# A token-major v projection fused with gate and router logits in the first stage of an attention and MoE layer

**Profile.** The page is one execution under the profiler, slowest core; times in us unless marked ns, Lnnn a source line. Parts: engine busy times, 40 slices in busy tenths (PEclk is TensorE's granted clock), DMA queues, the critical chain, the costliest instruction groups (busy, mean ns, idle before and its releaser), DMA issues. The chain is left out here.

```text
span 4303.0 us, 96676 instructions
## 1 busy us (share of the span) xinstructions
PE 3772.2 (88%) x24596; PEld 2145.5 (50%) x24916; DVE 2593.9 (60%) x7568; ACT 2283.3 (53%) x4381; POOL 1497.8 (35%) x3256
## 2 busy tenths in 40 slices
PE   8999358998998998998999999988959999999943
PEld 6666124444444444444444444444436666666632
DVE  3333756887887887887887888877722222222233
ACT  2222146777877777777877777777821122112200
POOL 2222133444444444444444444434411111111056
PEclk9889588999999999999999999999979999999976
DMA  5454294444444443444444443344455454444466
GB/s 169 157 166 156 62 61 115 121 115 109 123 121 109 115 122 106 116 123 110 119 120 114 113 124 108 112 112 108 110 130 157 144 152 139 146 149 146 138 200 206
DMA packets 505303, 551.45 MB, mean 128 GB/s; under 512 B 109008, under 2 KB 400912, under 8 KB 505040
## 3 DMA queue, kind: packets, MB, share of 16 engines
q1 hardware_dynamic: 488464, 514.66, 44.1%
q0 software_dynamic: 16576, 34.17, 3.0%
HBM read 329.20 MB, written 187.92 MB: 120 GB/s over the span
## 5 line engine op out<-in xcount | busy, mean ns | idle before, releaser
L1191 ACT ACTIVATE b_pr<-b_scores 128x512 f32<-128x512 f32 (+1 forms) x2816 | 1495.6, 593 | 286.3 <-PE b_scores L1120 169.7
L1239 DVE TENSOR_REDUCE b_bm<-b_ring 128x32 f32<-128x512 f32 (+3 forms) x2560 | 1424.0, 604 | 207.3 <-PE b_ring L1080 180.2
L1080 PE MATMUL b_ring<-b_k,b_q 96*128 96x512 bf16 (+3 forms) x2560 | 836.1, 361 | 144.7 <-DVE b_bm L1239 121.1
L1141 PE MATMUL b_acc_sel<-b_pr,b_vh 128*32 128x512 f32 (+3 forms) x5120 | 763.3, 557 | 0.0
L1120 PE MATMUL b_scores<-b_qx,b_k 128*128 128x512 bf16 (+3 forms) x2336 | 707.8, 353 | 4.0 <-ACT b_pr L1191 2.0
L1612 ACT ACTIVATE c_hT<-c_bank,c_b 128x512 f32<-128x512 f32 x256 | 175.9, 687 | 726.1 <-PE c_bank L1581 726.1
L1320 POOL TENSOR_SCALAR b_aug<-b_rep 128x192 bf16<-128x192 f32 (+3 forms) x256 | 364.1, 1422 | 390.4 <-DVE b_rep L1263 381.4
L1080 PEld LDWEIGHTS b_ring<-b_k,b_q 96*128 96x128 bf16 x2560 | 230.1, 98 | 536.8 <-DVE b_bm L1239 307.4
L1581 PE MATMUL c_bank<-c_xT,c_w 128*128 128x512 f32 x1024 | 450.2, 598 | 9.4 <-DVE c_xT L1620 9.3
L1591 PE MATMUL c_bank<-c_w,c_hT 128*128 128x256 f32 x2048 | 450.6, 381 | 0.0
L1591 PEld LDWEIGHTS c_bank<-c_w,c_hT 128*128 128x128 f32 x2048 | 387.2, 190 | 55.1
(11 more groups left out here) (174 smaller groups left out, 4901.9 us busy)
## 6 DMA issues: line engine op xcount, KB each, us to landing
b_qx<-qp_d SPq DMA_DIRECT2D x448, 192.0 KB, 3.1
accS_d<-b_accS_s SPq DMA_DIRECT2D x192, 256.0 KB
accB_d<-b_accB_s SPq DMA_DIRECT2D x256, 128.0 KB
b_qx<-b_stage SPq DMA_DIRECT2D x960, 32.0 KB, 1.8
c_ac<-accS_d SPq DMA_DIRECT2D x104, 256.0 KB
qp_d<-a_qpart SPq DMA_DIRECT2D x192, 128.0 KB
kp_d<-a_kpart SPq DMA_DIRECT2D x192, 128.0 KB
b_q<-qp_d SPq DMA_DIRECT2D x256, 96.0 KB, 2.0
```

Of the source, the lines that this page charges most:

```text
L1080: i = pe.matmul(out[:, 0:n], Q[p][0:QK, q0 + r * P:q0 + (r + 1) * P], K[p][0:QK, kk * CH:kk * CH + n], start=True, stop=not edge)
L1141: i = pe.matmul(out, VH[p][:, j, :], pr, start=value_starts(c)[g, kind, j, q], stop=False, tile_position=(0, col), skip_group_check=True)
L1191: act.activation(PR[gpar][:, at:at + wd], S[slot_of(v)][:, 0:wd], ACT.Exp).then_inc(exp_ok, 1)
L1239: dve.tensor_reduce(bm[par][:, r, 32 * kk:32 * kk + n // G], out[:, 0:n].rearrange("p (n g) -> p n g", g=G), AX.X, ALU.max).then_inc(reduc ...
```

**Old kernel.**

| What | Value |
|---|---|
| Time, median of 3 runs | 4314.47 us (4312.63 to 4319.37) |
| The profiled execution's own time, and its span | 4304.87 us, 4303.0 us |
| Busy over the span: PE, DVE, ACT, POOL | 88%, 60%, 53%, 35% |
| 0 to 230 us (phase A): PE, DVE, ACT, POOL | 212.22, 84.62, 50.70, 58.44 us |
| 0 to 230 us: DMA share, GB/s | 0.51, 158 |
| Last store of compressed keys issued | 440 us |

**Computes.**

```python
xn = layernorm(x)
q, k, v = (split_heads(xn @ W) for W in (Wq, Wk, Wv))
k_c = k.reshape(B, H, T // G, G * D) @ Wck          # compressed blocks
v_c = v.reshape(B, H, T // G, G * D) @ Wcv
out_c = attend(q, k_c, v_c); out_s = attend(q, top 4 blocks); out_l = attend(q, window of 32)
gates = softmax(q.mean(axis=1) @ Wg + bg)           # mean over the heads
att = (gates[..., 0:1] * out_c + gates[..., 1:2] * out_s + gates[..., 2:3] * out_l) @ Wo
logits = xn @ wg                                    # router: 8 experts, top 2
out = x + att + moe(xn, softmax(logits))
```

**Change tried.** v is made token by token: per 128 tokens one matmul of two passes gives 256 columns of v, 3 gate logits and 8 router logits. For the gate, Wq times Wg (Wg once for each head) is formed once at the start, by turning Wq. ScalarE and VectorE copy logits and v out of banks 6 and 7 in turn, GpSimd copies v into V, whose layout becomes token tile, head, feature, and TensorE turns the copy of v back to feature-major for the compression. ScalarE's copy of q to f32 goes. The diff, cut:

```diff
-        W = {n: sb(f"a_w{n}", [P, 2, DM]) for n in "qkv"}
+        W = {n: sb(f"a_w{n}", [P, 2, DM]) for n in "qk"}
+        WVG = sb("a_wvg", [P, 2, VG])          # VG = DM + 3 + E
+        WqT = sb("a_wqT", [P, 2, DM])
+        VS = [sb(f"a_vs{i}", [P, 4, DM]) for i in range(2)]
...
+        def put_v(eng, copy, who, b, cc, t):
+            full = bank[6 + t % 2]
+            eng.wait_ge(v_full, b * 16 + 4 * cc + t + 1)
+            copy(big["GL"][:, bass.ds(b * NT + 4 * cc + t, 1), :], full[:, DM:VG].unsqueeze(1))
+            eng.wait_ge(vs_free, b * 4 + cc + 1)
+            copy(VS[cc % 2][:, t, :], full[:, 0:DM]).then_inc(v_ok[who], 1)
...
# SyncE: WG's 8 loads go ahead of the second load of x
+            for h in range(8):
+                sp.dma_start(WG[D * h:D * h + D, :], d["Wg"]).then_inc(const_in, 16)
...
# GpSimd, each chunk, behind the pieces of q and k
+                    for who in "AD":
+                        pool.wait_ge(v_ok[who], b * 8 + 2 * cc + 3)
+                    land(pool, landed["P"])
+                    pool.tensor_copy(big["V"][:, 4 * cc:4 * cc + 4, bass.ds(b * H, H), :],
+                                     VS[p][:, :, :].rearrange("p t (h e) -> p t h e", h=H)).then_inc(vs_free, 1)
...
# ScalarE, each chunk
-                        if n == "q":
-                            act.copy(qT[:, f, :], full[:, :])
-                        else:
+                        if n == "k":
                             act.copy(kT[:, f, cc * CH:(cc + 1) * CH], full[:, :])
...
+                    for t in (0, 2):
+                        put_v(act, act.copy, "A", b, cc, t)
...
-                    put_v(act.copy, d_v(b, cc, 0), ring_bank("vt0", cc, last)).then_inc(freed["A"], 1)
+                    act.copy(vT[:, 0, cc * CH:(cc + 1) * CH], ring_bank("vt0", cc, last)[:, :]).then_inc(freed["A"], 1)
# VectorE likewise: put_v for t = 1 and 3, vT's second half; its copies of gate and router logits go
...
# TensorE, each chunk
-                    for m, (n, f) in enumerate((n, f) for n in "qkv" for f in range(2)):
+                    for m, (n, f) in enumerate((n, f) for n in "qk" for f in range(2)):
...
+                    for t in range(4):
+                        pe.wait_ge(v_ok["AD"[t % 2]], b * 8 + 2 * cc + t // 2 + 1)
+                        for k in range(2):
+                            i = pe.matmul(bank[6 + t % 2][:, 0:VG], xnT[p][:, k, t * P:(t + 1) * P], WVG[:, k, :],
+                                          start=(k == 0), stop=(k == 1))
+                        i.then_inc(v_full, 1)
...
-                    for t in range(4):
-                        for f in range(2):
-                            pe.matmul(out[:, 11 * t:11 * t + 3], qT[:, f, t * P:(t + 1) * P], WG[:, :], ...)
-                        for k in range(2):
-                            i = pe.matmul(out[:, 11 * t + 3:11 * t + 11], xnT[p][:, k, t * P:(t + 1) * P],
-                                          WR[:, k, :], start=False, stop=(k == 1), skip_group_check=True)
-                    i.then_inc(ring_full, 1)
...
+                    for who in "AD":
+                        pe.wait_ge(v_ok[who], b * 8 + 2 * cc + 3)
+                    for f in range(2):
+                        ring_wait(b, f"vt{f}", cc, last)
+                        out = ring_bank(f"vt{f}", cc, last)
+                        for t in range(4):
+                            i = pe.transpose(out[:, t * P:(t + 1) * P], VS[cc % 2][:, t, f * P:(f + 1) * P], ident[:, :])
                         i.then_inc(ring_full, 1)
# ahead of the compression: wait for the copies of the fourth chunk's turned v
+                at = units(last).index(("vt1", 3)) + 1
+                pe.wait_ge(freed["A"], freed_count(b, "A", at, last))
+                pe.wait_ge(freed["D"], freed_count(b, "D", at, last))
...
# TensorE, once, ahead of the first chunk
+            for f in range(2):
+                for k in range(2):
+                    i = pe.transpose(bank[2][:, f * DM + k * P:f * DM + (k + 1) * P], W["q"][:, k, f * P:(f + 1) * P], ident[:, :])
+            i.then_inc(wqT_full, 1)
+            pe.wait_ge(wqT_ok, 1)
+            for k in range(2):
+                for f in range(2):
+                    i = pe.matmul(bank[3][:, 3 * k:3 * k + 3], WqT[:, f, k * P:(k + 1) * P], WG[:, :], ...)
+            i.then_inc(wqg_full, 1)
...
# third stage, GpSimd
-                pool.tensor_copy(VH[r // NC % 2][:, :, 0:D].unsqueeze(1),
-                                 V[:, bass.ds(w * HEADS_W + r // NC, 1), :, :]).then_inc(vh_ok, 1)
+                pool.tensor_copy(VH[r // NC % 2][:, :, 0:D].unsqueeze(2),
+                                 V[:, :, bass.ds(w * HEADS_W + r // NC, 1), :]).then_inc(vh_ok, 1)
```

More of the change, by code:

```diff
@@ L47 @@
 E, KTOP, HID = 8, 2, 1024
+VG = DM + 3 + E
 N = B * T
@@ L323, in phase_a @@
         WG = sb("a_wgate", [P, 3])
-        WR = sb("a_wrouter", [P, 2, E])
         eps = sb("a_eps", [P, 1])
@@ L332, in phase_a @@
         rstd = sb("a_rstd", [P, 4])
-        qT = sb("a_qT", [P, 2, CH])
         kT = sb("a_kT", [P, 2, T])
@@ L343, in phase_a @@
         diag_in = sem("a_diag_in")
+        wqT_full, wqT_ok, wqg_full, wqg_ok = sem("a_wqT_full"), sem("a_wqT_ok"), sem("a_wqg_full"), sem("a_wqg_ok")
+        v_full, vs_free = sem("a_v_full"), sem("a_vs_free")
+        v_ok = {"A": sem("a_v_ok_act"), "D": sem("a_v_ok_dve")}
         zeroed = sem("a_zeroed")
@@ L358, in phase_a @@
         rest_ok = sem("a_rest_ok")
-        vT_ok = sem("a_vT_ok")
         second_ok = sem("a_second_ok")
@@ L363, in phase_a @@
         vcT_ok = sem("a_vcT_ok")
-        owner = {"xT0": "A", "xT1": "D", "gr": "D", "vt0": "A", "vt1": "D", "kcvc": "D", "vcT": "D"}
+        owner = {"xT0": "A", "xT1": "D", "vt0": "A", "vt1": "D", "kcvc": "D", "vcT": "D"}
         def units(last):
@@ L374, in units @@
                     out += [("xT0", cc + 1), ("xT1", cc + 1)]
-                out += [("gr", cc), ("vt0", cc), ("vt1", cc)]
+                out += [("vt0", cc), ("vt1", cc)]
             return out + [("kcvc", 0), ("vcT", 0)]
@@ L424, in _ @@
             sp.dma_start(ident[:, :], d["ident_f"]).then_inc(const_in, 16)
-            for n in "qkv":
+            for n in "qk":
                 sp.dma_start(W[n][:, :, :], d["W" + n].rearrange("(k p) n -> p k n", p=P)).then_inc(const_in, 16)
-            sp.dma_start(WR[:, :, :], d["wg"].rearrange("(k p) n -> p k n", p=P)).then_inc(const_in, 16)
+            sp.dma_start(WVG[:, :, 0:DM], d["Wv"].rearrange("(k p) n -> p k n", p=P)).then_inc(const_in, 16)
+            sp.dma_start(WVG[:, :, DM + 3:VG], d["wg"].rearrange("(k p) n -> p k n", p=P)).then_inc(const_in, 16)
+            for h in range(8):
+                sp.dma_start(WG[D * h:D * h + D, :], d["Wg"]).then_inc(const_in, 16)
             load(0, 1)
@@ L431, in _ @@
                 rows = slice(D * h, D * h + D)
-                sp.dma_start(WG[rows, :], d["Wg"]).then_inc(diag_in, 16)
                 sp.dma_start(WCK[rows, :, rows], d["Wck"].rearrange("(g d) o -> d g o", d=D)).then_inc(diag_in, 16)
@@ L464, in _ @@
             pool.sem_inc(third_ok, 1)
+            pool.sem_inc(vs_free, 2)
             with pool.Fori(0, B) as b:
@@ L491, in _ @@
             act.sem_inc(std_ok, 1)
+            act.sem_inc(v_ok["A"], 1)
             act.wait_ge(zeroed, 3)
@@ L506, in batch @@
                     for m, (n, f) in enumerate((n, f) for n in "qk" for f in range(2)):
-                        act.wait_ge(proj, b * 24 + 6 * cc + m + 1)
+                        act.wait_ge(proj, b * 16 + 4 * cc + m + 1)
                         full = bank[2 + m]
-                        if n == "q":
-                            act.copy(qT[:, f, :], full[:, :])
-                        else:
+                        if n == "k":
                             act.copy(kT[:, f, cc * CH:(cc + 1) * CH], full[:, :])
@@ L528, in _ @@
             deviation(0)
+            act.wait_ge(wqT_full, 1)
+            act.copy(WqT[:, 0, :], bank[2][:, 0:DM])
+            act.copy(WqT[:, 1, :], bank[2][:, DM:2 * DM]).then_inc(wqT_ok, 1)
             act.wait_ge(ring_full, 1)
@@ L543, in _ @@
             dve.sem_inc(rest_ok, 1)
-            dve.sem_inc(vT_ok, 1)
+            dve.sem_inc(v_ok["D"], 1)
             def normalise(b, cc):
@@ L577, in batch @@
                                                  part[n][p][:, 0, f, :], ALU.mult, ALU.subtract).then_inc(rest_ok, 1)
-                    for f in range(2):
-                        dve.wait_ge(proj, b * 24 + 6 * cc + 5 + f)
-                        dve.tensor_copy(vT[:, f, cc * CH:(cc + 1) * CH], bank[6 + f][:, :]).then_inc(vT_ok, 1)
+                    for t in (1, 3):
+                        put_v(dve, dve.tensor_copy, "D", b, cc, t)
                     if ahead:
@@ L583, in batch @@
                         dve.tensor_copy(xnT[1 - p][:, 1, :], ring_bank("xT1", cc + 1, last)[:, :]).then_inc(freed["D"], 1)
[L584 to L587, removed]
```

(33 more changed lines are left out.)

**Outcome.** Change in run time: -0.32%.

The changed kernel takes 4302.9 us (median of 11 runs, 4290.72 to 4310.11), the kernel before 4314.78 us beside it (11 runs, 4309.75 to 4321.24). The ratio is 0.9968 with a 95% interval of 0.9958 to 0.9978, so the change is worth 9 to 18 us, about 0.3%. 4288 us within 4264 to 4305 had been forecast: the direction and the range hold, the gain is about half of the forecast one.

What follows compares the result with a forecast made beforehand. The nearly full store queue was taken to bound the first stage; batch savings of 7, 3, 4 and 12 us, plus two or three from shorter waits, less 2.5, made about 26 us: 4288 us forecast, range 4264 to 4305.

Steps and rivals of the forecast that it cites:

- TensorE would get some 78 us shorter: First stage: router and gate matmuls, 80.2 us, go; v projection goes from 57.5 to near 59 us.
- The 80.2 us counted for the gate and router matmuls: First stage, TensorE: 41.2 + 39.0 us of matmuls that the change takes away, 5.0 us a chunk.
- the store queue would swallow most of it: First stage, SyncE: a chunk's 24 stores take about 20 us to issue, against TensorE's chunk of about 14 us.
- an earlier compression could win only the queue's 38.1 us of idle time: First stage: queue idle ahead of the compressed keys' stores, 38.1 us in four waits, bounds the gain.
- the sum, about 26 us: First stage: savings of 7, 3, 4 and 12 us, two or three more from shorter waits, less 2.5 us.
- The count: Second chunk's stores to compressed keys' stores: landing 2, copies, v matmuls and turning 9, compression 28.4, pieces 3; about 42.5 us.
- the two or three us that were to come from shorter waits for pieces: First stage: two or three us more saved because waits for pieces get shorter.
- The longer start: Ahead of the first chunk: the new weight product costs 2.5 us.
- the new layout of V and GpSimd's extra copy would lie off the path: Stages behind the first: GpSimd's extra copy of v and V's new layout lie off the path.
- The way to a slower kernel: Queue swallows the whole saving; attention's strided value copies and longer start cost some 15 us: 4330 us; slower, chance 0.05.

**Why the gain was about half of what was forecast.**

The main cause of the measured outcome is shown: the stores of the q and k pieces, in the form that they have, hold the first stage. SyncE's queue issues them, and there it is full: 24 stores of a chunk take about 20 us to issue, while TensorE's chunk, which the change cut, needs 12.87 us where nothing holds it. The change took 62.9 us of busy time from TensorE and the kernel won 12 us of 4315 (ratio 0.9968, 0.9958 to 0.9978). With only the order of rows in DRAM changed, so that a store's target is 128 rows of one stride instead of 8 heads of 16 rows and an issue takes 0.33 instead of 0.62 us, the changed kernel fell to 0.982 of the kernel before, some 64 us lower (0.9968 less 0.982, of 4314.78). With cheap stores (14 a chunk in the new row order) the kernel before did not gain (ratio 0.9992, 0.9982 to 1.0003), and the change was worth 76 us between the two. How the 64 us divide between the shorter issue and the faster transfer that came with it was not tried: with that order of rows the stores moved some 250 GB/s, where stores to 8 heads alone stayed near 192.

Point by point:

- That TensorE would get some 78 us shorter held in number: the two kernels with cheap stores differ by 75.9 us in the first stage, and by 78.9 us of TensorE's busy time in it (405.2 and 326.3). The way there was luck in part. The 80.2 us counted for the gate and router matmuls add up records that overlap: groups recorded at 0.59 us start 0.45 us apart, and from each start to the next they held TensorE for 61 us. What made up for the missing 19 us had been put at nothing: with cheap stores the change took q's matmuls from 79.1 to 63.2 us and the turning of v from 28.4 to 18.8, since the granted clock, 0.90 over the first stage before, was 0.99 after. The v matmuls came to 61.7 us, not 59. In the changed kernel as it stands the waits took part of this back: its clock was 0.93, and its v matmuls took 76.0 us.
- That the store queue would swallow most of it held, and so did the way: the pieces have two buffers, so the copies of the fourth chunk wait for the second chunk's stores. ScalarE's wait for landed stores rose from 5.1 to 64.0 us, and TensorE's new wait of 45 us, at the v matmuls, is the far end of that chain. It looks like a fault of the new v path and is none: with cheap stores it is 0.2 us.
- That an earlier compression could win only the queue's 38.1 us of idle time ahead of the compressed keys' stores was the right bound. 14.8 us of it are left.
- The step that failed is the size of the sum, about 26 us where the first stage of the trace won 14.9. The count: from the end of the second chunk's stores to the compressed keys' stores 42.5 us in each batch; the four batches measured 45.2, 44.3, 44.1 and 44.8, and 50.4, 46.1, 47.6 and 54.5 in the kernel before (which less 42.5 each is 28.6 us, not 26). In the second, landing took 2.7 us, not 2 (176.65 to 179.33 us), the copies, last v matmuls and turning 10.2, not 9 (to 189.49), the compression 28.2, not 28.4 (to 217.66), the pieces of the compressed keys 3.3, not 3 (to 220.93). Over four batches 20.2 us were won there where 26 had been counted (5.2, 1.8, 3.6 and 9.7 against 7, 3, 4 and 12).
- The other mis-sized term is the two or three us that were to come from shorter waits for pieces. The stretches from the compressed keys' stores to the end of the next batch's second chunk took 166.8 us in all, 2.5 more than before. There was hardly a wait to win: in the kernel before the queue had waited for pieces 8.6 us in three waits, 7.8 of it in one, ahead of the first stores. Why they grew a little was not tried.
- The longer start, by the product of Wq and Wg, cost 2.9 us where 2.5 had been counted. 20.2 less 2.5 less 2.9 is 14.9 us (from unrounded times).
- That the new layout of V and GpSimd's extra copy would lie off the path held as far as one trace of each kernel tells: the copies of values in the attention stage take 410 ns each in both kernels, and from the first of them to the end the changed kernel took 3823.3 us, the kernel before with cheap stores, which has the old layout, 3823.3 us as well. The kernel before itself took 3816.4 us there; 7 us is less than its own times spread (4309.75 to 4321.24), so a cost of a few us is not excluded. The way to a slower kernel needed a cost of some 15 us by the layout and the longer start together, and that did not appear.

**What to carry to other kernels.**

Before work is taken from the busiest engine, lay the queue that stores its results beside it: if its issues join end to end over a chunk, the engine's gain stays in waits for buffers. Here these waits stood at ScalarE's copies and at TensorE's v matmuls, not at the store. Read the length of an issue by line. Here a layout whose target is one regular run of 128 rows made it 0.33 instead of 0.62 us, and with cheap stores the change was worth some 76 us instead of 12, while the old kernel gained nothing from them. And before busy times of tiny matmuls are added up, look in the timeline how far apart they start.

**What the runs showed of the hardware.**

That the length of an issue hangs on the form of the target, 0.62 us for 8 heads of 16 rows and 0.33 us for 128 rows, whether 32 or 128 KB were stored, had not been expected.

Nor had the granted clock. In the kernel before with cheap stores it was 0.50 (1.2 GHz) from 153.64 to 155.38 us, behind a chunk's gate and router matmuls of 3 and 8 columns; the eight matmuls of q that followed took 4.28 us. Without those small matmuls, and with cheap stores, it was 1.00 (2.4 GHz) from 128 to 155 us, and q took 3.60.

Nor had the DMA engines' share. The DMA view of the changed kernel, 130 to 170 us in 40 slices (busy tenths of the 16 engines, then GB/s):

```profile
DMA  0598999955555555454554444599965555555555
GB/s 8 214 282 197 289 385 372 369 196 192 193 193 193 191 179 186 154 171 147 150 156 138 142 136 136 141 280 312 257 225 190 193 188 184 195 188 187 184 191 189
```

and of the same kernel with the rows reordered, 24 stores a chunk:

```profile
DMA  9979999997777699799999877777787777776777
GB/s 335 213 209 380 381 381 368 332 306 259 253 251 250 209 325 225 184 374 380 380 378 371 294 259 252 251 253 246 260 261 256 256 255 250 252 241 206 234 256 248
```

While stores are issued back to back, the share stands at about half and 136 to 197 GB/s with targets of 8 heads, and mostly at 0.7 and 250 GB/s with 128 rows. The Trainium skill, page "DMA: Bandwidth & Descriptors", section "Why a DMA increments its semaphore by 16 and not by 1", says that a DMA is spread over the largest number of engines up to 16 that divides the slowest dimension of both its sides, which would be 8 for the first form and 16 for the second. The trace agrees with that: where only such stores run, the first form stays at 4 to 6 tenths, near the half that 8 of 16 engines would give. The kernel before shows how much such stores can move. In the last batch, where it issues them faster (12 in 7.71 us), its DMA view from 342 to 412 us reads

```profile
DMA  9998555555875555555559555555555555555555
GB/s 211 268 383 303 191 192 192 192 191 192 283 250 193 192 197 179 192 191 192 192 192 335 198 193 187 191 192 191 193 189 193 191 201 192 191 193 191 192 192 192
```

and where only such stores run it stands near 192 GB/s. At that rate the 24 stores of a chunk, 128 KB each, take 16.4 us, an estimate, and TensorE's chunk only 12.87. In the first three batches of the changed kernel the issue is the narrower of the two: 12 stores in some 9.9 us are 159 GB/s, and the last of a chunk's stores had landed 2.7 us after its issue (second batch, second chunk). But by this estimate a shorter issue alone would still have left a chunk's stores longer than TensorE's chunk. How much of the 64 us, by which the order of rows shortened the changed kernel, is the faster transfer's stays open.
